# Leaving out waits that other waits imply, a later wait for the length mask, and another order of the late weight loads

## The diff under test

A wait is left out where PE, which works in order, had already passed the step waited for when it issued the step that the engine has just waited for: `later(before, it)` is true only where the one waited for comes after the other in PE's list. On PE itself the wait for a free bank comes behind the waits for inputs, and among several waits on one semaphore the highest value is waited for first, so that `once` leaves out the others. The wait for the length mask (and for the key mask) moves behind the score products, directly ahead of the products that read the mask. The loads of the wide key and value weights (1 MB each) become the first of the late loads. The cut diff (the same guard `later(...)` is set in the same way at the rings of XT, K, Q, Qw, Kw, V16, V2, V64, OT, OnT, CmT and the length mask, and `free_bank(it)` ahead of every kind of product):

```diff
@@ -279,7 +279,8 @@
                      ("weight", "g0"), ("context", 3), ("rows", "late"), ("masks", 0)] +
-                    [("weight", name) for name, _ in WEIGHTS[8:] if name not in TAKES_PLACE_OF] +
+                    [("weight", "k4"), ("weight", "v4")] +
+                    [("weight", name) for name, _ in WEIGHTS[8:] if name not in TAKES_PLACE_OF and name not in ("k4", "v4")] +
                     [("weight", name) for name in TAKES_PLACE_OF] + [("store", b) for b in range(BATCH)])
...
 XT_LAST = last_on_pe()
+AT_PE = {it: i for i, it in enumerate(ORDER["PE"])}
+
+
+def scores_item(u):
+
+    n = u // UNITS
+    return "S", n, u % UNITS // 2 if wide(n) else 0
...
+        def later(before, it):
+
+            return AT_PE[before] > AT_PE[it]
...
         def wait_keys_free(eng, n):
 
             i = AT["narrow"][n]
-            if i >= len(K2):
+            if i >= len(K2) and later(("S", INDEX["narrow"][i - len(K2)], 0), ("K", n, 0)):
                 eng.wait_ge(s_scores, last_unit(INDEX["narrow"][i - len(K2)]))
...
+            def released_at(key):
+
+                before = BANK_HELD_BEFORE_BY[key]
+                if not before:
+                    return 0
+                if before[0] == "unit":
+                    return done("exp", before[1])
+                return done("tile_act", before) if before in AT["tile_act"] else 0
+
+            def all_turned(units):
+
+                for u in sorted(units, key=lambda u: AT["tile_act"].get(("TP", u), 0), reverse=True):
+                    evicted(("TP", u))
+
             def free_bank(it):
 
-                for key in [("unit", u) for u in units_of(it)] if it[0] == "S" else [it]:
+                keys = [("unit", u) for u in units_of(it)] if it[0] == "S" else [it]
+                for key in sorted(keys, key=released_at, reverse=True):
                     before = BANK_HELD_BEFORE_BY[key]
                     if before and before[0] == "unit":
                         once(probs, done("exp", before[1]))
...
@@ -698,8 +725,6 @@
                 kind = it[0]
                 if it == ORDER["PE"][1]:
                     keep_busy(WARM_UP[1])
-                if kind in ON_TILES or kind == "S":
-                    free_bank(it)
...
                     _, j, b = it
@@ -711,23 +736,27 @@
                         pe.wait_ge(normed_act, done("norm_act", key))
                     else:
                         pe.wait_ge(normed, done("norm_end", key))
+                    free_bank(it)
                     turn_features(tile_of(it), X[lane(b)][:, :]).then_inc(tile_full, 1)
...
@@ -783,10 +816,7 @@
                     n, a = it[1], att(it[1])
                     evicted(("Q", n, 0))
                     wait_spread(once, n)
-                    if a in MASKED_BY_LENGTH:
-                        once(len_done, done("length", n))
-                    if a == 3:
-                        once(ready_masks, 1)
+                    free_bank(it)
                     q, k2 = on_ring(Q, "narrow", n), on_ring(K2, "narrow", n)
                     for c in range(KC):
...
                                              stop=(c == 1 and a in (2, 5)), skip_group_check=True)
                             if c == 1 and a in (2, 5):
                                 last.then_inc(s_scores, 1)
+                    if a in MASKED_BY_LENGTH:
+                        once(len_done, done("length", n))
+                    if a == 3:
+                        once(ready_masks, 1)
                     if a in MASKED_BY_LENGTH or a == 3:
...
                 elif kind == "PV":
 
                     n = it[1]
-                    for i in range(UNITS):
-                        evicted(("TP", UNITS * n + i))
                     evicted(("V", n, 0))
+                    all_turned(range(UNITS * n, UNITS * (n + 1)))
+                    free_bank(it)
                     if att(n) in NO_OUT_WEIGHT:
...
                     p, freed_by = Pr[P_HOME[("exp", u)]], P_FREED_BY[("exp", u)]
                     nm = on_ring(nmax, "max", u)
-                    if freed_by is not None:
+                    if freed_by is not None and later(freed_by, scores_item(u)):
                         act.wait_ge(tile_full, done("tile", freed_by))
...
                     once(cols_in, 16)
-                    once(tile_full, max(done("tile", ("CT", before)) for before in range(BATCH)))
-                    if i:
+                    for before in range(BATCH):
+                        if later(("CT", before), it):
+                            once(tile_full, done("tile", ("CT", before)))
+                    if i and later(("F2", INDEX["ff"][i - 1]), it):
                         act.wait_ge(tile_full, done("tile", ("F2", INDEX["ff"][i - 1])))
...
                     i = AT["wide_context"][g]
-                    if i >= len(OW):
+                    if i >= len(OW) and later(("E3", INDEX["wide_context"][i - len(OW)] // 2), it):
                         dve.wait_ge(tile_full, done("tile", ("E3", INDEX["wide_context"][i - len(OW)] // 2)))
...
                     i, q = AT["q0"][n], on_ring(Q, "narrow", n)
-                    if i >= 2:
+                    if i >= 2 and later(("L", INDEX["q0"][i - 2]), ("Q", n, 0)):
                         pool.wait_ge(tile_full, done("tile", ("L", INDEX["q0"][i - 2])))
```

More of the change, by code:

```diff
@@ L848, in _ @@
                     units = [UNITS * n + 2 * h + r for r in range(2)]
-                    for turned in units:
-                        evicted(("TP", turned))
                     evicted(("V", n, h))
+                    all_turned(units)
+                    free_bank(it)
                     for t in range(4):
@@ L870, in _ @@
                     if a == WIDE:
-                        for h in range(2):
-                            evicted(("PVW", 2 * n + h))
+                        for g in sorted((2 * n, 2 * n + 1), key=lambda g: AT["tile_dve"][("PVW", g)], reverse=True):
+                            evicted(("PVW", g))
                         parts = [part for h in range(2)
@@ L892, in _ @@
                     a = att(n)
-                    for c in range(1 if a == 1 else 2):
+                    for c in sorted(range(1 if a == 1 else 2), key=lambda c: AT["tile_act"][("F1", n, c)], reverse=True):
                         evicted(("F1", n, c))
+                    free_bank(it)
                     by_tokens(it, "g0" if a == 1 else "g1", split(H, (FF0 if a == 1 else FF1) // P), D)
@@ L908, in _ @@
                     i = AT["xt"][(j, b)]
-                    if i >= len(XT):
+                    if i >= len(XT) and later(XT_LAST[INDEX["xt"][i - len(XT)]], it):
                         act.wait_ge(tile_full, done("tile", XT_LAST[INDEX["xt"][i - len(XT)]]))
@@ L941, in _ @@
                         wait_spread(once, before)
-                        if att(before) in MASKED_BY_LENGTH:
+                        if att(before) in MASKED_BY_LENGTH and later(("L", before), it):
                             act.wait_ge(tile_full, done("tile", ("L", before)))
@@ L958, in _ @@
                     if a == WIDE:
-                        if n % LANES:
+                        if n % LANES and later(("S", n - 1, h), it):
                             act.wait_ge(s_scores, max(done("s_unit", UNITS * (n - 1) + 2 * h + r) for r in range(2)))
@@ L966, in _ @@
                     i, q = AT["narrow"][n], on_ring(Q, "narrow", n)
-                    if i >= len(Q):
+                    if i >= len(Q) and later(("S", INDEX["narrow"][i - len(Q)], 0), it):
                         act.wait_ge(s_scores, last_unit(INDEX["narrow"][i - len(Q)]))
@@ L981, in _ @@
                     i, v = AT["value"][n], on_ring(V16, "value", n)
-                    if i >= len(V16):
+                    if i >= len(V16) and later(("PV", INDEX["value"][i - len(V16)]), it):
                         act.wait_ge(tile_full, done("tile", ("PV", INDEX["value"][i - len(V16)])))
@@ L1002, in _ @@
                     p, freed_by = Pr[P_HOME[("turned", u)]], P_FREED_BY[("turned", u)]
-                    if freed_by is not None:
+                    if freed_by is not None and later(freed_by, it):
                         act.wait_ge(tile_full, done("tile", freed_by))
@@ L1009, in _ @@
                     i = AT["context"][n]
-                    if i >= len(OT):
+                    if i >= len(OT) and later(("E1", INDEX["context"][i - len(OT)]), it):
                         act.wait_ge(tile_full, done("tile", ("E1", INDEX["context"][i - len(OT)])))
@@ L1016, in _ @@
                     i = AT["narrow_pv"][n]
-                    if i >= len(OnT):
+                    if i >= len(OnT) and later(("E3", INDEX["narrow_pv"][i - len(OnT)]), it):
                         act.wait_ge(tile_full, done("tile", ("E3", INDEX["narrow_pv"][i - len(OnT)])))
@@ L1152, in _ @@
                     dve.wait_ge(tile_act, done("tile_act", ("CT", b)))
-                    if b >= len(CmT):
```

(7 more changed lines are left out.)

## The computation

```python
# x: 32 x 128 tokens x 256 features; ctx_1024: the context; float32, 16 heads
def _mha(x, kv, Wq, Wk, Wv, mask, causal):            # attentions 0 and 1, head size 16
    Q, K, V = (einsum of x, kv, kv with Wq, Wk, Wv) * mask[:, None]
    energy = jnp.einsum('bhsk,bhtk->bhst', Q, K)
    lengths = jnp.sum(energy[:, :, 0, :] != 0, axis=-1)
    energy = jnp.where(cols >= lengths[:, :, None, None], -jnp.inf, energy)   # the length mask
    if causal:
        energy = jnp.where(cols[None, :] > cols[:, None], -jnp.inf, energy)
    score = jax.nn.softmax(energy / sqrt(dk), axis=-1)
    return (score @ V) * mask, heads side by side
# layer 0: attention 0 (x, causal), norm, attention 1 (context), norm, relu feed-forward 256, norm
# layer 1: attention 2 (x, square mask), norm, attention 3 (context, key mask), norm,
#          gelu feed-forward 1024, norm; biases and an output weight each
# layer 2: attention 4 (context, head size 64: "wide"), output weight, norm
# layer 3: attention 5 (context, head size 16), output weight, norm
```

## Where the time went without the edit

| | |
|---|---|
| time, median of 3 runs | 305.52 us (304.33 to 305.86) |
| span of the profiled execution, slowest core | 304.1 us |
| spans of the 8 cores | 302.4 to 304.1 us, clock 0.995 to 0.999 |
| PE busy | 291.8 us (96%) |
| PE weight loads busy | 248.3 us (82%) |
| VectorE busy | 224.2 us (74%) |
| ScalarE busy | 224.5 us (74%) |
| GpSimd busy | 133.2 us (44%) |
| DMA | 17.34 MB, nearly all of it before 53 us |

### Its profile

How to read it: one execution, slowest core, us unless ns; L and a number is a source line. 1 busy time by engine, 2 the same in 40 slices (tenths; PEclk the granted TensorE clock), 3 DMA queues, 4 the chain that set the end, 5 groups by cost and what they waited for, 6 DMA issues and landing times.

```text
span 304.1 us, 8494 instructions; the slowest of 8 cores (302.4 to 304.1 us)
## 1 busy us (share of the span) xinstructions
PE 291.8 (96%) x2968; PEld 248.3 (82%) x2968; DVE 224.2 (74%) x733; ACT 224.5 (74%) x697; POOL 133.2 (44%) x204
## 2 busy tenths in 40 slices
PE   7998999999999999999999999999999999999992
PEld 4887788878778977898889989988898996778881
DVE  3399977668889889999874359466137738988786
ACT  2389997875899979997996679792547158776890
POOL 2101143035534776775664304755301504257863
PEclk9999999999999999999999999999999999999999
DMA  7999992000010000400001100000000000000002
GB/s 152 281 299 333 348 334 97 1 2 3 1 37 1 3 0 2 129 15 0 2 1 68 73 2 2 2 2 2 0 2 2 1 2 1 2 2 1 2 1 71
DMA packets 8826, 17.34 MB, mean 57 GB/s; under 512 B 848, under 2 KB 5712, under 8 KB 8144
## 3 DMA queue, kind: packets, MB, share of 16 engines
q1 hardware_dynamic: 8784, 16.80, 17.6%
HBM read 16.28 MB, written 0.52 MB: 55 GB/s over the span
## 4 chain that ended last, share of the span: by engine, by line
PE 71%; ACT 11%; DVE 10%; issue 5%; DMA 1%; POOLq 0%; SPq 0%; POOL 0%; ACTq 0%; DVEq 0%
PE bank L660 43%; PE bank L665 11%; ACT Pr L996 7%; PE bank L794 6%; DVE bank L1207 3%; PE bank L832 3%; PE bank L670 3%; PE bank L776 3%; ACT Pr L1005 2%; PE bank L856 2%; DVE nmax L1207 1%; DMA W<-w_k 1%; DVE psum L1218 1%; PE bank L821 1%; DVE nmax L1211 1%
## 5 line engine op out<-in xcount | busy, mean ns | idle before, releaser
L996 ACT ACTIVATE Pr<-bank,nmax 128x128 f32<-128x128 f32 x384 | 108.6, 432 | 13.3 <-DVE nmax L1211 10.5
L1392 POOL TENSOR_TENSOR Pr<-Pr,prec 128x512 f32<-128x512 f32 x64 | 65.9, 1040 | 50.4 <-DVE prec L1224 50.1
L660 PE MATMUL bank<-XT,W 128*128 128x128 f32 x512 | 66.3, 281 | 1.2 <-ACT XT L919 0.5
L660 PEld LDWEIGHTS bank<-XT,W 128*128 128x128 f32 x512 | 62.8, 196 | 5.2 <-issue 3.9
L1005 ACT ACTIVATE Pr<-bank 128x512 f32<-128x512 f32 x96 | 55.8, 660 | 4.8 <-PE bank L665 4.6
L1211 DVE TENSOR_REDUCE nmax<-bank 128x4 f32<-128x512 f32 x64 | 41.4, 682 | 22.1 <-PE bank L776 11.4
L665 PE MATMUL bank<-C,Pr 128*128 128x128 f32 x384 | 53.7, 276 | 0.6 <-ACT Pr L996 0.2
L665 PEld LDWEIGHTS bank<-C,Pr 128*128 128x128 f32 x384 | 43.6, 141 | 6.8 <-issue 3.6
L1218 DVE TENSOR_REDUCE psum<-Pr 128x4 f32<-128x512 f32 x64 | 43.0, 672 | 5.5 <-ACT Pr L996 5.4
L1364 POOL TENSOR_SCALAR rstd<-mv 128x1 f32<-128x1 f32 x32 | 6.1, 190 | 74.4 <-DVE mv L1270 73.8
L794 PE MATMUL bank<-K,Q 32*128 32x256 f32 x320 | 22.9, 399 | 2.1 <-ACT Q L970 0.8
(11 more groups left out here) (111 smaller groups left out, 469.3 us busy)
## 6 DMA issues: line engine op xcount, KB each, us to landing
RV<-row_vec SPq DMA_DIRECT2D x1, 2304.0 KB, 17.8
W<-w_k SPq DMA_DIRECT2D x5, 256.0 KB, 14.1
W<-w_q SPq DMA_DIRECT2D x5, 256.0 KB, 14.0
W<-w_v SPq DMA_DIRECT2D x5, 256.0 KB, 9.8
W<-w_f SPq DMA_DIRECT2D x1, 1024.0 KB, 11.8
W<-w_g SPq DMA_DIRECT2D x1, 1024.0 KB, 16.5
W<-w_k SPq DMA_DIRECT2D x1, 1024.0 KB, 18.7
W<-w_v SPq DMA_DIRECT2D x1, 1024.0 KB, 13.8
```

Of the source, the lines that this page charges most:

```text
L660: last = pe.matmul(dst, a, b, start=(k == 0), stop=(k == len(lhsTs) - 1))
L996: last = act.activation(p[:, i * P:(i + 1) * P], scores_of(u)[:, i * P:(i + 1) * P], ACT.Exp, bias=nm[:, i:i + 1], scale=sign)
L1392: pool.tensor_tensor(p, p, on_ring(prec, "sums", u)[:, :].unsqueeze(2).to_broadcast([P, UH, P]), ALU.mult).then_inc(p_scaled, 1)
```

## Timing with the edit

Run time went down by 1.0%.

| | before | after |
|---|---|---|
| time, median (7 runs each) | 304.8 us | 302.1 us |
| ratio, 95% interval | | 0.9897 (0.9872 to 0.9922) |
| span of the profiled execution, slowest core | 304.1 us | 300.3 us |
| instructions of that core | 8494 | 8154 |
| share of the chain on VectorE / "issue" | 10% / 5% | 4% / 1% |

One of the 7 executions after (348.19 us), like a few of the later runs, had one die at a lower clock; such executions count in the medians of this table and are left out of every ratio and every other number. The kernel became 1.0% faster (0.8 to 1.3%).

What follows compares the result with a forecast made beforehand. TensorE was taken to bound the kernel almost everywhere the change acts. Mask 0.5 us, early waits 0.7 us and later waits 0.7 us summed to 1.9 us, from 305.5 to 303.6 us, range 301.6 to 305.7 us.

Steps and rivals of the forecast that it cites:

- TensorE bounds the kernel: Almost everywhere the change acts: TensorE is the limit, busy 49.60 of 50 us from 200 to 250 us at full clock.
- The limit drawn from it: From 200 to 250 us: no dropped wait can give back more than 0.4 us, plus what modelled ends of matmuls hide.
- this remainder: From 200 to 250 us: what the modelled ends of matmuls hide, allowed on top of the 0.4 us, without a size.
- The new load order brings nothing: Late loads: TensorE stops once for w_k, 0.4 us in all; wide keys already arrive in time, so no gain.
- The length mask gives 0.5 us: Score products: two TensorE stops, 0.7 us together, vanish with 16 products (1.15 us) ahead of the wait; 0.5 us counted.
- The waits left out give 1.4 us: Time to pass 12 waits on the path: 6 in the early stretch (0.7 us), 6 in the rest (0.7 us).
- the early stretch that ScalarE leads: From 18 to 43 us: ScalarE is busy 24.98 of 25 us, TensorE idles 1.87 us; 6 waits there give 0.7 us.
- The way to end slower: Third attention's first products or fused bias rows: narrow weights 6 us later, stop of some 2 us, 307.5 us; chance 0.1 for slower.

## Looking back

### Why the prediction was right in its range and wrong about the loads and the price of a wait

The prediction was 303.6 us with a range of 301.6 to 305.7 us, and faster by over 0.5% held to be likeliest; the kernel took 302.1 us, 1.0% less than before (ratio 0.9897, 0.9872 to 0.9922). The direction and the range held, the gain was undersized (0.6% forecast). It had counted down from 305.5 us, the median of 3 executions; the median of 7 was 304.8 us, so 0.7 of the 1.5 us between forecast and time lie in the start and 0.8 us in the gain (1.9 us forecast, 2.7 us measured).

The main cause of the outcome is the waits that were left out, 340 wait instructions in each core, together with the moved wait for the length mask. With these and the old load order, the median core was 2.31 us faster (302.38 to 300.07 us), and the time between the 21st and the last matmul 2.55 us shorter. By that second measure ScalarE's 258 waits left out alone give 1.14 us, TensorE's waits with the moved mask wait 1.26 us, VectorE's and GpSimd's 0.47 us. Two places make up 0.9 us of it. Near 200 us a table load of 1.28 us stood behind one of ScalarE's separate waits and could begin only after it; with the wait gone the load ran ahead, and TensorE gained 0.56 us within 2 us. Near 240 us a stop of TensorE for VectorE closed, 0.35 us. The second cause is the load order, which keeps what the waits give: without it the time was 0.9938 of before (0.9913 to 0.9963), with it 0.9897 (0.9872 to 0.9922) and, measured again, 0.9907 (0.9878 to 0.9936). These intervals overlap; that the order counts is shown by the stops that it closes.

- *TensorE bounds the kernel.* It held: after the change it is busy 50.00 of 50 us from 200 to 250 us. The limit drawn from it was too low. Its idle time there was 0.40 us, and yet the kernel gained 1.0 us between 194 and 246 us (2.15 us ahead at the one, 3.12 us at the other). Two matmuls that start 0.52 us or 0.43 us apart, where 0.11 us is the normal distance, show little or no idle time, since the modelled end of the first covers it. The prediction named this remainder and gave it no number.
- *The new load order brings nothing.* This step failed, twice. It was read from core 3 alone, where TensorE didn't stop for the wide key weight; on core 0 of the same execution it had stopped 1.7 us. And it was judged at the old pace. Alone the new order did change nothing (ratio 1.001, 0.9984 to 1.0035), but with TensorE's waits left out and the old order, the work reached that weight earlier, one core stopped 3.5 us for it, its clock was 0.50 in the 3.2 us that followed, and the time was 0.3% longer than before; with the new order added it was 0.7% shorter (ratio 0.9934). In the whole it is about 1 us of the slowest core: all waits with the old order put it 1.7 us below before (303.24 to 301.53 us), the full change 2.7 us (304.19 to 301.50 us, another chip).
- *The length mask gives 0.5 us.* Both stops closed by 0.41 us and 0.35 us, more than was counted, but half came back: the value product after the first was now reached too early and waited 0.41 us longer. With that move alone the median core gained 0.25 us, the matmuls 0.38 us, and the time showed nothing (1.000, 0.9975 to 1.0024). The term was of the right kind and somewhat too large.
- *The waits left out give 1.4 us: 6 on the path in the early stretch that ScalarE leads, 6 more in the rest, 0.11 us each, the time to pass one.* The term was too small (of the 2.55 us, 0.38 us are the mask's, and 2.2 us are left), and its working failed in price and place. The price was read from VectorE's waits near 231 us; leaving these very waits out gave nothing, 0.40 us from the operation ahead to the one behind with them and without. On ScalarE, five wait instructions among twelve exps cost 0.01 us together. What counted most was what stood behind a wait: the exp near 200 us started 1.65 us after its row maxima, with the table load between, and 0.27 us after them once the wait was gone. And it did not come early: at 45 us, at the end of the stretch that ScalarE leads, leaving out ScalarE's waits had given 0.04 us and the full change 0.34 us with the mask's part in it; 2.2 of its 2.56 us came later. That the sum stayed in the range is in part luck: the table load and the stop near 240 us were not in it. How the rest, some 1.3 us, divides among small steps is open; over all 340 instructions 2.2 us is 6 ns each, so most of them lay where they cost nothing. Why VectorE's pause of 0.34 us ahead of the stop near 240 us went is open too, and so is how TensorE's part divides between fewer waits and their new order.
- *The way to end slower: narrow weights that arrive 6 us later.* It did not happen. From 40 to 60 us core 0 of the kernel after shows no wait at all, and from 45 us to the end no core's table of waits has a weight in it. The loads were not all over at 53 us, as the prediction had it (about 14 of 17.3 MB were; three weights were issued at 83, 123 and 163 us), but the narrow ones were.

### What to carry to other kernels

A wait that other waits imply can be costly even when it is long satisfied, and where this kernel showed how, it was not by the time to pass it. It had made another wait of the same instruction stand ahead as an instruction of its own, and what lay between that wait and its user, a table load of 1.28 us, waited as well. So look at what stands behind a separate wait on an engine that others wait for. When a change makes work arrive earlier, look at each load it can now run into, on every core and not on the one that the page of the profile shows; the cores of one execution differed by 4 us and more in when a load was issued. And where the slowest core makes the time, read a small change by the median core of many executions too: its spread (one standard deviation over the executions of one kernel before) was 0.2 to 0.3 us here, where stops of single cores moved the slowest by 1 to 3 us.

### What the runs showed of the hardware that was not expected

- A table load on ScalarE (1.28 us) ran ahead of the wait of the exp that needs it when that wait was part of the exp, and began 0.3 us after the wait when the wait was an instruction of its own.
- A stop of 3.5 us at one load cost more than itself. TensorE's clock fell to the 1.2 GHz level (0.50) from 53.3 to 56.5 us, and 16 matmuls took 3.62 instead of 1.95 us. After a stop of 2.3 us near the start of another run the clock was 0.50 from 10 to 12 us. A stop of 1.7 us for the same weight in the kernel before left it at 1.00 on core 0 (the same 16 matmuls took 2.02 us).
- The same load was issued at 28.99 us on core 3 and at 33.06 us on core 0 of one execution, and took 8.57 us to issue on the latter. With eight cores loading, the moment at which a weight is there differed by core and by execution.
